# A transformer layer with routed experts: the first normalisation folded into weights and softmax scale, routing moved ahead of the scores

**Profiler page.** The page is one execution under the profiler, slowest core; times in us unless marked ns, Lnnn a source line. Parts: engine busy times, 40 slices in busy tenths (PEclk is TensorE's granted clock), DMA queues, the critical chain, the costliest instruction groups (busy, mean ns, idle before and its releaser), DMA issues.

```text
span 72.8 us, 1551 instructions
## 1 busy us (share of the span) xinstructions
PE 63.0 (87%) x537; PEld 45.5 (63%) x537; DVE 45.6 (63%) x176; ACT 33.5 (46%) x98; POOL 19.3 (26%) x61
## 2 busy tenths in 40 slices
PE   5969798999999599089788998999999999999900
PEld 1233484747643358058762444999999989998700
DVE  1144999979989999999998855025224313245440
ACT  3334327896333694460343466745553515632400
POOL 5506999704350015000035415011101101010000
PEclk9999999999999999955999999999999999999997
DMA  0998999999100000000000000000000000000023
GB/s 0 246 348 188 355 302 308 426 419 390 56 9 0 0 0 5 0 0 0 0 0 9 0 0 0 0 5 0 0 9 5 0 0 0 0 9 0 0 65 97
DMA packets 3628, 5.91 MB, mean 81 GB/s; under 512 B 673, under 2 KB 2338, under 8 KB 3618
## 3 DMA queue, kind: packets, MB, share of 16 engines
q1 hardware_dynamic: 3474, 5.52, 22.2%
q10 hardware_dynamic: 144, 0.26, 1.5%
HBM read 5.52 MB, written 0.26 MB: 79 GB/s over the span
## 4 chain that ended last, share of the span: by engine, by line
PE 50%; DVE 29%; DMA 5%; POOL 4%; ACT 4%; issue 3%; DVEq 0%; ACTq 0%; POOLq 0%
PE bank L994 12%; PE bank L1005 10%; PE bank L1024 7%; PE bank L964 6%; DMA x_sb<-in_x 5%; PE bank L943 3%; PE bank L1013 3%; DVE xn L571 2%; DVE qk L580 2%; DVE sc L586 2%; POOL rstd L265 2%; PE bank L782 2%; DVE take L528 2%; DVE stats L559 2%; PE bank L845 2%
## 5 line engine op out<-in xcount | busy, mean ns | idle before, releaser
L994 PE MATMUL bank<-xg,w_sb 128*128 128x144 f32 x64 | 9.4, 292 | 0.3 <-DVE xg L732 0.3
L994 PEld LDWEIGHTS bank<-xg,w_sb 128*128 128x128 f32 x64 | 8.2, 190 | 0.9 <-issue 0.9
L426 ACT ACTIVATE hid<-bank 128x288 f32<-128x288 f32 x16 | 6.5, 406 | 4.6 <-PE bank L994 4.4
L1005 PE MATMUL bank<-w_sb,hid 128*128 128x128 f32 x64 | 8.5, 276 | 0.0
L1005 PEld LDWEIGHTS bank<-w_sb,hid 128*128 128x128 f32 x64 | 7.9, 192 | 0.0
L1024 PE MATMUL bank<-ys,takeT 128*128 128x128 bf16 x108 | 7.4, 219 | 0.0
L1024 PEld LDWEIGHTS bank<-ys,takeT 128*128 128x128 bf16 x108 | 6.6, 98 | 0.5 <-ACT ys L437 0.2
L746 DVE TENSOR_TENSOR ys<-ysr,ys 128x128 bf16<-128x128 f32 x9 | 2.6, 292 | 6.5 <-ACT ys L437 6.5
L964 PE MATMUL bank<-take,xn 128*128 128x512 bf16 (+1 forms) x36 | 6.3, 327 | 0.3 <-ACT xn L412 0.2
L738 DVE TENSOR_SCALAR ys<-bank,slot_gate 128x128 f32<-128x128 f32 x9 | 3.2, 350 | 5.5 <-PE bank L1005 4.7
L334 POOL COPY hid_over<-hid 128x64 f32<-128x64 f32 x8 | 1.9, 238 | 17.5 <-ACT hid L426 17.5
(11 more groups left out here) (134 smaller groups left out, 129.6 us busy)
## 6 DMA issues: line engine op xcount, KB each, us to landing
w_sb<-in_w SPq DMA_DIRECT2D x8, 512.0 KB, 8.3
ws_sb<-in_w_self SPq DMA_DIRECT2D x1, 320.0 KB, 4.3
wc_sb<-in_w_cross ACTq DMA_DIRECT2D x1, 256.0 KB, 3.0
x_sb<-in_x SPq DMA_DIRECT2D x1, 256.0 KB, 3.8
ctx_sb<-in_ctxT SPq DMA_DIRECT2D x1, 256.0 KB, 4.1
out<-acc SPq DMA_DIRECT2D x2, 128.0 KB, 2.2
row_sb<-in_rows SPq DMA_DIRECT2D x1, 192.0 KB, 3.7
idx_sb<-in_exp_idx SPq DMA_DIRECT2D x1, 4.0 KB, 3.7
```

The lines of the kernel that those rows point to most:

```text
L426: a.activation(hidr[:, e % 2, 2 * c:2 * c + 2], bank[HR_BANK[e][c]][:, 0:2 * CAP].rearrange("p (c n) -> p c n", c=2), ACT.Gelu).then_inc(s ...
L994: last = mm(bank[HR_BANK[e][c // 2]][:, c % 2 * CAP:(c % 2 + 1) * CAP], w1_sb[:, e, c * 128:(c + 1) * 128], xg[:, e], start=True, stop=True)
L1005: last = mm(bank[YS_BANK[e]][:, 0:D], hidr[:, e % 2, c, 0:CHUNK], w2_sb[:, e, c], start=(c == 0), stop=(c == FC - 1))
```

**Starting point.**

- time, median of 3 runs: 74.49 us (74.0 to 75.42)
- profiled execution: time / span of the core: 74.49 us / 72.8 us
- TensorE busy: 63.0 us (87%), 537 instructions
- VectorE busy: 45.6 us (63%), 176 instructions
- ScalarE busy: 33.5 us (46%), 98 instructions
- GpSimd busy: 19.3 us (26%), 61 instructions
- chain of waits, by engine: PE 50%, DVE 29%, DMA 5%, POOL 4%, ACT 4%

**Reference program.**

```python
x = x + cross(_layernorm(x), ctx)   # 2 heads of 64; here s is the batch, 128 queries;
                                    # causal: only the first 128 of 2048 context rows count
x = x + self_attn(_layernorm(x))    # 16 heads of 8, over the 4 positions, toroidal bias
x = x + experts(_layernorm(x))      # 8 experts, 2 of them per token, indices and weights given

def cross(n, c):                    # softmax over keys, causal mask
    q, k, v = n @ Wq.T, c @ Wk.T, c @ Wv.T
    return softmax(q @ k.T / 8 + causal) @ v @ Wp.T + bp
def self_attn(n):
    q, k, v = split((n @ w_tor.T + b_tor) @ in_proj_w.T + in_proj_b)
    return softmax(q * 8 ** -0.5 @ k.T + toroidal) @ v @ out_w.T + out_b
```

**Change tried.** The query weights lose their mean over the features, so the mean of `x` drops out of the scores; the scores are made from `x` itself, which comes a second time, transposed, by DMA, and the factor 1/std of each row is applied as the exponent's scale, with minus the row's maximum times that factor as its bias. Transfers are reordered and split. One-hots of the routing are made ahead of the scores, and `slots_taken` and `owner` move. The bias of the self attention's in-projection is held as a high and a low part in float32r.

```diff
 sync:
-            sp.dma_start(x_sb[:], x.rearrange("s b d -> b s d")).then_inc(s["x_in"], 16)
+            sp.dma_start(wqk_sb[:], w_qk).then_inc(s["wqk_in"], 16)
             sp.dma_start(ctx_sb[:], ctxT[:, :, 0:B]).then_inc(s["ctx_in"], 16)
+            sp.dma_start(x_sb[:], xb).then_inc(s["x_in"], 16)
+            sp.dma_start(wvp_sb[:], w_vp).then_inc(s["wvp_in"], 16)
...
 scalar:
-            act.dma_start(wc_sb[:], w_cross).then_inc(s["wc_in"], 16)
+            act.dma_start(idx_sb[:], exp_idx).then_inc(s["idx_in"], 16)
+            act.dma_start(xT_sb[:], xT).then_inc(s["xT_in"], 16)
...
+            folded(0)
+            keys_in(0, 0, 1)
+            keys_in(0, 1, 1)
+            keys_in(1, 0, 2)
+            folded(1)
             act.wait_ge(s["vp_ps"], 1)
             a.activation(vp_sb[:, 0].rearrange("p h d -> p (h d)"), bank[VP_BANK[0]][:, 0:XH * D], ACT.Copy).then_inc(s["vp_done"], 1)
             def exponential(t, h):
                 act.wait_ge(s["score_done"], XH * t + h + 1)
-                a.activation(prob[:, t, h], nscore[:, t, h], ACT.Exp, bias=nmax[:, t, h:h + 1], scale=-1.0,
+                act.wait_ge(s["nbias_done"], t + 1)
+                a.activation(prob[:, t, h], score[:, t, h], ACT.Exp, bias=nbias[:, t, h:h + 1], scale=rstd[0][:, t:t + 1],
                              accum_out=psum_row[:, t, h:h + 1]).then_inc(s["exp_done"], 1)
...
             act.wait_ge(s["bqkv_ps"], 1)
             a.activation(bqkv[0:1, :], bank[BQKV_BANK][0:1, 0:3 * D], ACT.Copy).then_inc(s["bqkv_done"], 1)
+            act.wait_ge(s["bias_in"], 16)
+            act.wait_ge(s["bqkv_r_zeroed"], 1)
+            act.wait_ge(s["bqkv_done"], 1)
+            a.activation(bqkv_r[0:33, :], bqkv[0:33, :], ACT.Copy).then_inc(s["bqkv_hi"], 1)
             probs_by_key(S - 1)
...
 vector: ahead of the scores: pick, picked, unpicked, then
+            dve.wait_ge(s["wqk_in"], 16)
+            v.bn_stats(wq_stats[:], wqk_sb[:, 0]).then_inc(s["wq_stats_done"], 1)
+            dve.wait_ge(s["wq_stats_done"], 1)
+            v.bn_aggr(wq_mv[:], wq_stats[:]).then_inc(s["wq_mv_done"], 1)
+            dve.wait_ge(s["wq_mv_done"], 1)
+            v.tensor_scalar(wq[:], wqk_sb[:, 0], wq_mv[:, 0:1], None, ALU.subtract).then_inc(s["wq_done"], 1)
 then code, most, slots_taken(0), statistics of x, and
+            dve.wait_ge(s["mask_done"], 1)
+            masked_scores(0)
+            exponent_bias(0)
...
+            masked_scores(3)
+            exponent_bias(3)
+            slots_taken(1)
             dve.wait_ge(s["vp_ps"], 3)
             v.tensor_copy(vp_sb[:, 1:3].rearrange("p s h d -> p (s h d)"), bank[VP_BANK[1]][:]).then_inc(s["vp_mid_done"], 1)
+            slots_taken(2)
+            dve.wait_ge(s["bqkv_hi"], 1)
+            v.tensor_tensor(bqkv_r[HALVES:HALVES + 33], bqkv[0:33], bqkv_r[0:33].bitcast(F32), ALU.subtract).then_inc(s["bqkv_lo"], 1)
...
                 if w == S:
-                    slots_taken(1)
+                    slots_taken(3)
...
                 products(t)
-                if t < 2:
-                    slots_taken(2 + t)
+                if t == 0:
+                    dve.wait_ge(s["ident_done"], 1)
+                    v.tensor_reduce(owner[:].rearrange("p (h j) -> p h j", j=QUAD),
+                                    ident[:].rearrange("p (j h n) -> p h j n", j=QUAD, n=OVER), AX.X, ALU.add).then_inc(s["owner_done"], 1)
...
 tensor: rank products first, then
+            pe.wait_ge(s["wq_done"], 1)
+            fold(0, wqk_sb[:, 1], wq)
+            pe.wait_ge(s["ctx_in"], 16)
+            keys(0)
+            keys(1)
+            pe.wait_ge(s["wvp_in"], 16)
+            fold(1, wvp_sb[:, 0], wvp_sb[:, 1])
+            pe.wait_ge(s["xT_in"], 16)
+            for t in range(S):
+                scores(t)
+            pe.wait_ge(s["fold_done"], 2 * XH)
             values(0)
...
-                mm(bank[QKV_BANK[t]][:, 0:3 * D], ones[:], bqkv[:], start=True, stop=False)
+                mm(bank[QKV_BANK[t]][:, 0:3 * D], ones_r[:], bqkv_r[:], start=True, stop=False)
...
-            pe.wait_ge(s["bqkv_done"], 1)
+            pe.wait_ge(s["bqkv_lo"], 1)
             bias_1(0)
```

More of the change, by code:

```diff
@@ L28, with perceiver_layer @@
 BF16 = mybir.dt.bfloat16
-def perceiver_layer(nc, x, ctxT, w_cross, w_self, cols, in_bias, rows, exp_idx, exp_wt, w1, w2, out):
-    S, B, D = x.shape
+F32R = mybir.dt.float32r
+def perceiver_layer(nc, xb, xT, ctxT, w_qk, w_vp, w_self, cols, in_bias, rows, exp_idx, exp_wt, w1, w2, out):
+    B, S, D = xb.shape
     XH, DK = 2, D // 2
@@ L47, in perceiver_layer @@
     EPS = 1e-5
-    FOLD_BANK = [0, 3]
+    FOLD_BANK = [[0, 3], [0, 4]]
     KQ_BANK = [1, 2]
-    XNT_BANK = 5
     WQKV_BANK = 7
@@ L75, in perceiver_layer @@
     RUN = 4
+    HALVES = 64
+    BROWS = HALVES + 33
     XNT2_BANK = [0, 3, 4, 6]
@@ L95, in perceiver_layer @@
         ctx_sb = sb("ctx_sb", [128, S, B])
-        wc_sb = sb("wc_sb", [128, 4, D])
+        xT_sb = sb("xT_sb", [128, S, B])
+        wqk_sb = sb("wqk_sb", [128, 2, D])
+        wvp_sb = sb("wvp_sb", [128, 2, D])
         ws_sb = sb("ws_sb", [128, 5, D])
@@ L109, in perceiver_layer @@
         half = sb("half", [128, S])
+        wq_stats = sb("wq_stats", [128, 6])
+        wq_mv = sb("wq_mv", [128, 2])
+        wq = sb("wq", [128, D])
         fold_sb = sb("fold_sb", [128, 2, XH, D])
@@ L115, in perceiver_layer @@
         wqkv_sb = sb("wqkv_sb", [128, 3, D])
-        bqkv = sb("bqkv", [128, 3 * D])
-        ones = sb("ones", [128, 128])
+        bqkv = sb("bqkv", [HALVES, 3 * D])
+        bqkv_r = sb("bqkv_r", [BROWS, 3 * D], F32R)
+        ones_r = sb("ones_r", [BROWS, 128], F32R)
         warm = sb("warm", [128, 512], BF16)
@@ L120, in perceiver_layer @@
         iota_e = sb("iota_e", [128, E])
-        idx_f = sb("idx_f", [128, S, TOPK])
+        unpicked = sb("unpicked", [128, S, E])
         pick = sb("pick", [128, TOPK, S, E])
@@ L129, in perceiver_layer @@
         rstd = [sb(f"rstd{i}", [128, S]) for i in range(3)]
-        xn = [sb(f"xn{i}", [128, S, D]) for i in range(3)]
-        xnT = [sb(f"xnT{i}", [128, S, B]) for i in range(3)]
+        xn = [None] + [sb(f"xn{i}", [128, S, D]) for i in range(1, 3)]
+        xnT = [None] + [sb(f"xnT{i}", [128, S, B]) for i in range(1, 3)]
         xbp = sb("xbp", [128, S, D])
-        nscore = sb("nscore", [128, S, XH, B])
-        nmax = sb("nmax", [128, S, XH])
+        score = sb("score", [128, S, XH, B])
+        smax = sb("smax", [128, S, XH])
+        nbias = sb("nbias", [128, S, XH])
         prob = sb("prob", [128, S, XH, B])
@@ L213, in _ @@
         def _(sp):
-            sp.dma_start(x_sb[:], x.rearrange("s b d -> b s d")).then_inc(s["x_in"], 16)
+            sp.dma_start(wqk_sb[:], w_qk).then_inc(s["wqk_in"], 16)
             sp.dma_start(ctx_sb[:], ctxT[:, :, 0:B]).then_inc(s["ctx_in"], 16)
+            sp.dma_start(x_sb[:], xb).then_inc(s["x_in"], 16)
+            sp.dma_start(wvp_sb[:], w_vp).then_inc(s["wvp_in"], 16)
+            sp.dma_start(row_sb[:], rows.rearrange("(o r) d -> o r d", o=1).to_broadcast([128, 3, D])).then_inc(s["rows_in"], 16)
             sp.dma_start(ws_sb[:], w_self).then_inc(s["ws_in"], 16)
-            sp.dma_start(idx_sb[:], exp_idx).then_inc(s["route_in"], 16)
-            sp.dma_start(wt_sb[:], exp_wt).then_inc(s["route_in"], 16)
-            sp.dma_start(btor_sb[:], cols).then_inc(s["bias_in"], 16)
+            sp.dma_start(btor_sb[:], cols).then_inc(s["btor_in"], 16)
             sp.wait_ge(s["bqkv_zeroed"], 1)
             sp.dma_start(bqkv[32:33, :], in_bias).then_inc(s["bias_in"], 16)
-            sp.dma_start(row_sb[:], rows.rearrange("(o r) d -> o r d", o=1).to_broadcast([128, 3, D])).then_inc(s["rows_in"], 16)
+            sp.dma_start(wt_sb[:], exp_wt).then_inc(s["wt_in"], 16)
             for p in range(E // 2):
@@ L243, in _ @@
             g = nc.gpsimd
-            g.memset(bqkv[:], 0.0).then_inc(s["bqkv_zeroed"], 1)
             g.memset(ident[:], 0.0).then_inc(s["ident_zeroed"], 1)
+            g.iota(iota_e[:], pattern=[[1, E]], base=0, channel_multiplier=0,
+                   allow_small_or_imprecise_dtypes=True).then_inc(s["iota_done"], 1)
             pool.wait_ge(s["ident_zeroed"], 1)
@@ L249, in _ @@
                             pattern=[[-1, 128]], channel_multiplier=1).then_inc(s["ident_done"], 1)
[L250 to L253, removed]
             g.memset(ones_b[:], 1.0).then_inc(s["ones_b_done"], 1)
@@ L258, in _ @@
                             pattern=[[1, 128]], channel_multiplier=-1).then_inc(s["tri_done"], 1)
[L259 to L273, removed]
             g.iota(slot_no[:], pattern=[[1, CHUNK]], base=0, channel_multiplier=0,
@@ L278, in _ @@
                    allow_small_or_imprecise_dtypes=True).then_inc(s["slot_done"], 1)
+            g.memset(half[:], -0.5).then_inc(s["half_done"], 1)
+            g.memset(bqkv[:], 0.0).then_inc(s["bqkv_zeroed"], 1)
+            g.memset(mask[:], 0.0).then_inc(s["mask_zeroed"], 1)
```

(170 more changed lines are left out.)

13 lines of the change are left out of this document (6 added, 7 removed).

**Effect.** New time over old: 1.0479, so slower.

The changed kernel takes 78.52 us at the median (77.73 to 80.34) against 74.96 us (74.0 to 76.45) for the kernel before, run beside it. The ratio is 1.0479, 95% interval 1.0424 to 1.0534: 3.6 us slower. The span of the profiled execution grew from 72.8 to 76.5 us.

What follows compares the result with a forecast made beforehand. VectorE was taken to bind from the first exponentials to the second normalisation. Row sums 3.5 us later, less 1.7 (slot comparisons) and 0.4 (wait), plus 0.3 (owner reduction), made 1.7 us more: 76.1 us, range 74.5 to 77.3.

Steps and rivals of the forecast that it cites:

- Scores earlier, exponentials hardly: Ahead of the softmax: scores end near 9.6 us, but the first exponential starts near 10.6 against 11.40, only 0.8 earlier.
- The gate: Ahead of the row sums, VectorE waits for a ScalarE copy behind all eight exponentials; bias copy at 15.8, row sums at 17.2.
- 3.5 later: Start of the softmax's row sums on VectorE: 17.2 us instead of 13.75.
- the forecast 1.7: Whole kernel: 3.5 - 1.7 - 0.4 + 0.3 = 1.7 us more.
- The returns: Behind the row sums' start: two slot comparisons save 1.7 us, VectorE's wait for TensorE 0.44; owner reduction adds about 0.3.
- The strongest case for the other side: Exponentials start with the scores, near 9.1 us, so the gate opens 1.5 us earlier: 74.5 us, not slower.

**Why the prediction was right in its direction and too small.**

The prediction said slower, 76.1 us with an upper bound of 77.3; 78.52 us was measured. (Of the 2.4 us between the two, 0.5 is that the kernel before took 74.96 beside it, where the prediction started from 74.49.) Its mechanism was right; one term was too small, and TensorE's clock was put at nothing. The main cause is the wait of VectorE, ahead of the softmax's row sums, for the high part of the in-projection bias: 3.28 us of idle time that stood in the way of everything behind it. With the split of the bias taken out of the changed kernel it took 73.33 us, 0.974 of the kernel before; with the split alone put into the kernel before it took 79.24 us, 1.052 of it; and with the same subtraction moved behind three turns of VectorE's loop (and the last tile's output product ahead of the bias product on TensorE) the changed kernel took 74.3 us, 0.987.

Point by point:

- Scores earlier, exponentials hardly: the prediction put the first exponential at 10.6 us, 0.8 earlier than before, because the copy of the first values stands ahead of it in ScalarE's program. It came at 10.94, 0.46 earlier. The copy ended ScalarE's idle time of 1.84 us, as foreseen; the keys started at 5.88 where 5.3 was assumed.
- The gate, VectorE's wait for the high part: the prediction let 5.2 us pass from the first exponential to the bias copy, as before. It was 5.55: each of the eight exponentials had become longer, 0.48 us where it had been 0.39, and part of that 0.7 us fell into time in which ScalarE had been idle before. Besides the bias, the exponential's scale now comes from a tile too. The Trainium skill, "ScalarE: Activation LUTs", section "What ACT_TABLE_LOAD costs", says that each such per-partition operand adds about 93 ns; the rows agree, with 0.09 us. From the start of the bias copy, through second copy and subtraction, it was 1.72 us to the row sums, where 1.4 was allowed. That the bias copy comes late because it follows the exponentials on ScalarE is not all: the product that it copies ended on TensorE at 16.26, 0.23 us ahead of the copy.
- So the term that was mis-sized first is "3.5 later" for the row sums: they started 4.46 us later, 18.21 against 13.75. This is 1.0 of the 1.9 us that are missing between the forecast 1.7 and the measured 3.6, a third of it each from the first exponential (0.34 later than forecast), from the way to the bias copy (0.35) and from there to the row sums (0.3).
- A term that the sum lacked: TensorE's clock. The prediction saw that VectorE would stand still, but not that TensorE, which lives on VectorE's tiles there, would then be idle for 3.95 us. The granted clock behind it was 0.50, 1.2 GHz, for some 3 us; the first projection took 1.49 us and VectorE waited 0.56 us for a later one. With TensorE kept busy by 16 products that nothing uses the clock stayed at 1.00, the stretch from the row sums to the end of the self attention's head sums was 0.8 us shorter, and the ratio was 1.027 in place of 1.048, which is 1.6 us with intervals that leave 0.9 to 2.2. So 0.8 us are shown for the clock; whether it cost more is open.
- The returns were sized rightly: two slot comparisons and a wait of 0.44 us less behind the row sums, the owner reduction more, 1.8 us in all. With the split taken out of the changed kernel, from the row sums to the end of the head sums (the self attention's sums over each head) it took 13.04 us where the kernel before took 14.97, 1.9 less. In the changed kernel itself the clock took 0.8 of that back, and the delay fell from 4.46 to 3.3 us.
- The strongest case for the other side, exponentials that start with the scores, did not come: they waited for the values, as the program's order said.

VectorE executed nothing in those 3.28 us (14.34 to 17.62) although the inputs of the first tile's row sums and residual lay ready: its two exponentials were done by 12.0, and its output product had started at 12.85 and taken 0.71. The Trainium skill, "PSUM — Partial Sum Buffer", section "Engine vs sequencer instructions", says that the queues of ScalarE, VectorE and GpSimd are strictly first in, first out; the trace agrees.

**What to carry to other kernels.**

A cheap instruction in the program of the engine that sets the pace costs what it waits for, not what it takes: the split with its 0.55 us subtraction cost about 5 us (78.52 against 73.33) while the subtraction stood ahead of work that needed nothing of it, and about 1 us (74.3) when it stood behind three turns of the loop. When an operation is added to such an engine, follow what it waits for back through the other engines' programs, and give it a place at which that will long have arrived. When an engine stands still, look next at the engine that it feeds: TensorE's clock fell to 0.50 behind the wait here, and that cost 0.8 us more. A stretch at half clock need not cost anything: in the kernel before, where VectorE stayed busy, 3 us at 0.50 cost nothing that the traces show.

**What the runs showed of the hardware that was not expected.**

- Executions of one and the same kernel differ in the first products: with the subtraction moved later, the keys took 1.97 us in one profiled execution and 3.67 in another, while the granted clock in the rows is 1.00 in both. What makes the difference was not found.
- TensorE's clock fell in the kernel before without such a long wait: after 2.2 us (28.8 to 31.0) in which it was busy for 0.47 us, the granted clock was 0.50 from 31.0 to 34.0.
- The float32r product of the bias (97 rows, 384 columns, one matmul) took 0.41 us at a granted clock of 1.00, where the float32 one (two matmuls) took 0.81. That is a saving on TensorE, which did not set the pace there: with the float32 product back VectorE waited for no product between row sums and head sums, and the kernel took 73.33 us; with float32r and the subtraction later it took 74.3.
